# One semaphore for both readers of a set's banks, counts held in registers, and tails projected before the sum

### What does this kernel compute?

```
h = concat([patches @ W_tok.T + b_tok, txt], axis=1)          # 32 x 164 x 256
h = h + causal_attention(layernorm(h), W_Q, W_K, W_V)
x = layernorm(h)
q, k, v = split_heads(x @ W_qkv)                                # 16 heads of 16
sim = mean over heads of cos(q_g, q[:, 5:]); sim scaled to 0..1 over all; pos = sim > 0.9
logits = q @ k.T / 4
x_pos, x_neg = attention over (5 registers + tokens with pos), over (5 registers + the others)
out = registers: (x_pos + x_neg) / 2; token: that of its own class
h = h + out @ W_proj + b_proj
```

### What was edited?

Each set gets a semaphore `freed[i]`, which both its maximum and its exponential increase; TensorE, and GpSimd's `negate`, wait for that one count. The semaphores of the copied products, the normalized rows and the residuals are split, one for each part. `Held` keeps each count that TensorE computes from the loop's variable in a register, so that equal counts are computed once. Waits that an earlier wait of TensorE implies are dropped. The first part of the projection, the tails, waits for ScalarE's copy and no longer for GpSimd's sum, which does not write the tails.

```diff
+class Held:
+    def __init__(self, eng):
+        self.eng, self.kept = eng, {}
+
+    def __call__(self, count):
+        if isinstance(count, int):
+            return count
+        key = count.min_val, count.max_val
+        if key not in self.kept:
+            self.kept[key] = self.eng.snap(count)
+        return self.kept[key]
...
+        freed = [sem(f"freed{i}") for i in range(NSETS)]
+        os_ready = [sem(f"os_ready{G}") for G in range(2)]
+        on_ready = [sem(f"on_ready{i}") for i in range(2)]
+        out_ready = [sem(f"out_ready{i}") for i in range(3)]
...
+        def freed_after(n):
+
+            return 2 * n if not isinstance(n, int) else min(n + 1, B) + max(n - 1, 0)
...
             def negate(n, k, half):
 
-                pool.wait_ge(s["a_max"], NG * n + NG)
+                pool.wait_ge(freed[NG - 1], freed_after(n))
...
-            def waits_a(i, n, k, half):
-                if i == 0:
-                    pe.wait_ge(ld_stack[k], half * 128 + 128)
-                    if isinstance(n, int) and n < HEAD:
-                        pe.wait_ge(ld_head[n], 64)
-                need(pe, s["a_max"], NG * n + i - 1)
-                pe.sem_inc(s["pe_turn"], 1)
-
-            def waits_b(i, n, k, half):
-                if i == 0:
-                    pe.wait_ge(ld_shift[k], half * 64 + 64)
-                    if isinstance(n, int) and n == 0:
-                        pe.wait_ge(s["b_clear"], 4)
-                need(pe, s["e_ready"], NG * n + i - 1)
-                pe.sem_inc(s["pe_turn"], 1)
+            held = Held(pe)
+
+            def queries_loaded(n, k, half):
+                pe.wait_ge(ld_stack[k], held(half * 128 + 128))
+                if isinstance(n, int) and n < HEAD:
+                    pe.wait_ge(ld_head[n], 64)
+
+            def shift_loaded(n, k, half):
+                pe.wait_ge(ld_shift[k], held(half * 64 + 64))
+                if isinstance(n, int) and n == 0:
+                    pe.wait_ge(s["b_clear"], 4)
+
+            def banks_free(i, n):
+
+                if not isinstance(n, int) or n > 0 or i >= 2:
+                    pe.wait_ge(freed[(i - 2) % NG], held(freed_after(n if i >= 2 else n - 1)))
+                    pe.sem_inc(s["pe_turn"], 1)
...
                     has_b = not isinstance(n, int) or n >= 2
-                    if has_b:
-                        waits_b(i, older[0], older[2], older[1])
-                    waits_a(i, n, k, half)
+                    if i == 0:
+                        if has_b:
+                            shift_loaded(older[0], older[2], older[1])
+                        queries_loaded(n, k, half)
+                        pe.sem_inc(s["pe_turn"], 1)
+                    banks_free(i, n)
...
-                    if G == 0:
-                        pe.wait_ge(s["vm_ready"], 3 * n + 3)
-                    need(pe, s["os_ready"], 2 * n + G)
-                    pe.wait_ge(s["e_ready"], NG * n + 4 * G + 4)
-                    pe.sem_inc(s["pe_turn"], 1)
+
+
+                    if G == 1:
+                        if isinstance(n, int) and n == B - 1:
+                            pe.wait_ge(freed[NG - 1], freed_after(n + 2))
+                        pe.wait_ge(os_ready[0], held(n + 1))
+                        pe.sem_inc(s["pe_turn"], 1)
...
             def c1_first(n, k, half):
 
-                pe.wait_ge(s["os_ready"], 2 * n + 2)
-
-                need(pe, s["out_ready"], 3 * pair_of(n, half, k) + k % 2)
-                need(pe, s["of_copied"], n)
+
+                if k % 2 == 0:
+                    need(pe, out_ready[2], held(pair_of(n, half, k)))
+                else:
+                    pe.wait_ge(out_ready[0], held(pair_of(n, half, k) + 1))
+                pe.wait_ge(os_ready[1], held(n + 1))
...
-                    if part < 2:
-                        pe.wait_ge(s["of_ready"], n + 1)
+
+                    pe.wait_ge(s["of_copied" if part == 0 else "of_ready"], held(n + 1))
...
-                    nc.scalar.activation(em[:, i, :], pB[i % 2][:, 0:3 * TQ], ACT.Exp).then_inc(s["e_ready"], 1)
+                    nc.scalar.activation(em[:, i, :], pB[i % 2][:, 0:3 * TQ], ACT.Exp).then_inc(freed[i], 1)
...
-                              AX_X, ALU.max).then_inc(s["a_max"], 1)
+                              AX_X, ALU.max).then_inc(freed[i], 1)
```

More of the change, by code:

```diff
@@ L949, in second_phase @@
         HEAD = 4
-        names = ("set_up dve_set_up a_done a_max mh_ready mt_done mt_evac b_done b_clear e_ready pv_done os_ready c1_done rd_ready on_ready "
-                 "c2_done of_copied of_ready vm_set vm_ready pool_turn f_done hb_ready out_ready pe_turn").split()
+        names = ("set_up dve_set_up a_done mh_ready mt_done mt_evac b_done b_clear pv_done c1_done rd_ready "
+                 "c2_done of_copied of_ready vm_set vm_ready pool_turn f_done hb_ready pe_turn").split()
         s = {n: sem(n) for n in names}
+        freed = [sem(f"freed{i}") for i in range(NSETS)]
+        os_ready = [sem(f"os_ready{G}") for G in range(2)]
+        on_ready = [sem(f"on_ready{i}") for i in range(2)]
+        out_ready = [sem(f"out_ready{i}") for i in range(3)]
         ld_head = [sem(f"ld_head{j}") for j in range(HEAD)]
@@ L1023, in biased @@
                 p = pair_of(n, half, k)
-                need(pool, s["out_ready"], 3 * p)
+                need(pool, out_ready[2], p)
                 pool.tensor_tensor(hb[:, 0:2, :], h0[:, bass.ds(p * 2, 2), :], bp[:, :].rearrange("p (a d) -> p a d", a=1).broadcast_to([P, 2, D]),
@@ L1087, in store_out @@
                 pp = k // 2
-                sp.wait_ge(s["out_ready"], 3 * p + 3)
+                sp.wait_ge(out_ready[2], p + 1)
                 sp.dma_start(out[bass.ds(p * 2, 2), 0:P, :].rearrange("b t d -> t b d"), ot[pp][:, 0:2, :]).then_inc(st_out[pp], 16)
@@ L1199, in emit @@
                     n = B - 2 + m
-                    waits_b(i, n, n % 4, n // 4)
+                    if i == 0:
+                        shift_loaded(n, n % 4, n // 4)
+                    banks_free(i, n + 2)
                     for u in range(3):
@@ L1230, in max_rows @@
             def max_rows(n, k, half):
-                pe.wait_ge(s["mh_ready"], n + 1)
                 if k % 2 == 0:
-                    need(pe, s["out_ready"], 3 * (pair_of(n, half, k) - 2) + 2)
+                    need(pe, out_ready[1], held(pair_of(n, half, k) - 1))
+                pe.wait_ge(s["mh_ready"], held(n + 1))
                 pe.transpose(pM16[0:3 * NSETS, 0:P], mh[k % 2][:, :], ident16[:, :]).then_inc(s["mt_done"], 1)
             def c1_first(n, k, half):
-                pe.wait_ge(s["os_ready"], 2 * n + 2)
-                need(pe, s["out_ready"], 3 * pair_of(n, half, k) + k % 2)
-                need(pe, s["of_copied"], n)
+                if k % 2 == 0:
[3 more added lines that the diff above has]
+                pe.wait_ge(os_ready[1], held(n + 1))
                 for a in range(4):
@@ L1247, in c1_tail @@
             def c1_tail(n, k, half):
-                pe.wait_ge(s["mt_evac"], upto(n + 3, B))
+                pe.wait_ge(s["mt_evac"], held(upto(n + 3, B)))
                 pe.sem_inc(s["pe_turn"], 1)
@@ L1254, in c2 @@
             def c2(n, k, half):
-                pe.wait_ge(s["on_ready"], 2 * n + 2)
+                pe.wait_ge(on_ready[1], held(n + 1))
                 for c in range(KC):
@@ L1324, in emit @@
                     nc.scalar.activation(os_[:, 2 * G:2 * G + 2, :], pO[:, :, G * TQ:G * TQ + P], ACT.Copy)
-                    nc.scalar.activation(ost[:, :, GAP * G:GAP * G + QTAIL], pO[:, :, G * TQ + P:(G + 1) * TQ], ACT.Copy).then_inc(s["os_ready"], 1)
+                    nc.scalar.activation(ost[:, :, GAP * G:GAP * G + QTAIL], pO[:, :, G * TQ + P:(G + 1) * TQ], ACT.Copy).then_inc(os_ready[G], 1)
                 return emit
@@ L1419, in emit @@
                                              in1=rd[0:r, i, 0:heads].rearrange("p (h a) -> p h a", a=1).broadcast_to([r, heads, DH]),
-                                             op0=ALU.mult, op1=ALU.mult).then_inc(s["on_ready"], 1)
+                                             op0=ALU.mult, op1=ALU.mult).then_inc(on_ready[i], 1)
                 return emit
@@ L1431, in emit @@
                     if part == 1:
-                        dve.tensor_tensor(ot[pp][0:PT, 2, :], pX[0:PT, 1, 0:D], hb[0:PT, 2, :], ALU.add).then_inc(s["out_ready"], 1)
+                        dve.tensor_tensor(ot[pp][0:PT, 2, :], pX[0:PT, 1, 0:D], hb[0:PT, 2, :], ALU.add).then_inc(out_ready[1], 1)
                     else:
                         j = part // 2
-                        dve.tensor_tensor(ot[pp][:, j, :], pX[:, 0, j * D:(j + 1) * D], hb[:, j, :], ALU.add).then_inc(s["out_ready"], 1)
+                        dve.tensor_tensor(ot[pp][:, j, :], pX[:, 0, j * D:(j + 1) * D], hb[:, j, :], ALU.add).then_inc(out_ready[part], 1)
                 return emit
```

### What did one profiled run look like?

One profiled execution on the slowest core, in us unless ns is written; L12 is line 12 of the kernel. 1 busy time (PEld: TensorE's weight loads), 2 busy tenths in 40 slices (PEclk: granted clock), 3 DMA queues, 4 the chain that ended last, 5 costly groups with the idle time before them and its releaser, 6 DMA issues.

```text
span 618.7 us, 24466 instructions
## 1 busy us (share of the span) xinstructions
PE 563.4 (91%) x8641; PEld 385.4 (62%) x8641; DVE 417.7 (68%) x1084; ACT 331.9 (54%) x859; POOL 139.5 (23%) x348
## 2 busy tenths in 40 slices
PE   4767899999999999978997999999999999999995
PEld 3655677777776777656774655555555555555552
DVE  0246778888888888873155677777777777777731
ACT  0015355656565565553325566666667666666671
POOL 4010111221121122310202133223322233322320
PEclk9978999999999999998997699999999999999997
DMA  7741155444554533469211132233322233322100
GB/s 229 210 141 48 54 94 87 96 89 105 103 98 96 117 73 72 108 143 122 42 15 27 49 89 83 81 92 91 84 68 78 80 91 87 83 84 77 57 25 23
DMA packets 67370, 53.94 MB, mean 87 GB/s; under 512 B 44568, under 2 KB 56728, under 8 KB 67320
## 3 DMA queue, kind: packets, MB, share of 16 engines
q1 hardware_dynamic: 67320, 53.27, 36.8%
HBM read 30.19 MB, written 18.19 MB: 78 GB/s over the span
## 4 chain that ended last, share of the span: by engine, by line
PE 75%; DVE 9%; ACT 5%; issue 5%; POOL 2%; DMA 2%; SPq 1%; DVEq 0%; POOLq 0%; ACTq 0%
PE pO L1227 13%; PE pP L484 11%; PE pB L1175 9%; PE pX L1280 9%; PE pX L1244 3%; PE pP L454 3%; PE pV L484 3%; PE pS L484 3%; PE pB L167 3%; PE pO L167 3%; PE pT L491 3%; ACT of L1330 2%; PE pX L1258 2%; PE pA L1175 2%; DVE x L800 2%
## 5 line engine op out<-in xcount | busy, mean ns | idle before, releaser
L1396 DVE TENSOR_REDUCE mx<-pA 128x3 f32<-128x492 f32 x256 | 159.4, 664 | 77.9 <-PE pA L1175 77.7
L1336 ACT ACTIVATE em<-pB 128x507 f32<-128x507 f32 x256 | 142.0, 592 | 34.7 <-PE pB L1175 34.4
L1175 PE MATMUL pB<-early 51*64 51x169 f16 (+1 forms) x1536 | 92.3, 243 | 5.7 <-DVE mx L1396 2.2
L1175 PE MATMUL pA<-early 50*64 50x164 f16 (+1 forms) x1536 | 90.2, 241 | 0.0
L1227 PE MATMUL pO<-em,vm 128*32 128x169 f32 (+1 forms) x2048 | 81.6, 322 | 0.0
L1175 PEld LDWEIGHTS pB<-early 51*64 51x64 f16 (+1 forms) x1536 | 55.8, 104 | 38.9 <-issue 30.2
L1280 PE MATMUL pX<-wp,of 128*128 128x256 f32 (+2 forms) x256 | 56.4, 413 | 12.7 <-POOL of L1044 12.7
L484 PE MATMUL pP<-x2t,wqk 128*128 128x328 f16 x384 | 59.9, 306 | 4.2 <-DVE x2t L848 2.7
L1227 PEld LDWEIGHTS pO<-em,vm 128*32 128x32 f32 (+1 forms) x2048 | 40.9, 109 | 31.5 <-issue 24.8
L1175 PEld LDWEIGHTS pA<-early 50*64 50x64 f16 (+1 forms) x1536 | 52.5, 105 | 1.7 <-issue 1.7
L484 PEld LDWEIGHTS pP<-x2t,wqk 128*128 128x128 f16 x384 | 35.7, 98 | 25.4 <-issue 5.5
(11 more groups left out here) (174 smaller groups left out, 1004.5 us busy)
## 6 DMA issues: line engine op xcount, KB each, us to landing
q_stack<-qhl SPq DMA_DIRECT2D x64, 84.5 KB, 3.5
k_stack<-khl SPq DMA_DIRECT2D x64, 82.0 KB, 5.1
early<-k_stack SPq DMA_DIRECT2D x64, 82.0 KB
early<-q_stack SPq DMA_DIRECT2D x56, 89.8 KB
vall<-x2t SPq DMA_DIRECT2D x15, 328.0 KB, 4.8
out<-ot SPq DMA_DIRECT2D x16, 256.0 KB
early<-xt SPq DMA_DIRECT2D x9, 384.0 KB, 3.7
h<-txt SPq DMA_DIRECT2D x16, 184.0 KB
```

What stands on the lines that cost most here:

```text
L1175: mm = pe.matmul(bank[c][GAP * m:GAP * m + w, u * rw:(u + 1) * rw], left[k][at:at + rows, slot * lw + c0:slot * lw + c0 + w], right[k][at: ...
L1336: nc.scalar.activation(em[:, i, :], pB[i % 2][:, 0:3 * TQ], ACT.Exp).then_inc(s["e_ready"], 1)
L1396: dve.tensor_reduce(mx[k % 2][:, 3 * first:3 * first + 3], pA[first % 2][:, 0:3 * T].rearrange("p (u t) -> p u t", t=T), AX_X, ALU.max).th ...
```

### How fast was the old version?

| | before |
|---|---|
| time, median of 3 (lowest, highest) | 619.62 us (618.3, 620.17) |
| profiled execution, its time | 620.52 us |
| its span | 618.7 us |
| TensorE busy | 563.4 us (91%) |
| VectorE busy | 417.7 us (68%) |
| ScalarE busy | 331.9 us (54%) |
| GpSimd busy | 139.5 us (23%) |
| share of TensorE in the chain that ended last | 75% |
| share of "issue" in that chain | 5% |

### What was predicted before the run?

The prediction took TensorE to bound the second phase. From 619.6 us it took 6 for the tails and 6 for waits and counts, and gave 2 back: about 610 us, between 601 and 617.

### Did it help?

Change in run time: -1.1%.

The kernel takes 612.38 us (610.24 to 615.57), against 619.62 us before: a ratio of 0.989 with a 95% interval from 0.9844 to 0.9937, so it is faster by 7.2 us. The profiled execution took 612.12 us, against 620.52 us before.

The account below looks back on a forecast made before the run.

Parts of the forecast that it names:

- TensorE bounds the phase: Second phase, where all of the change lies: TensorE is busy 28.34 of 30 us from 420 to 450 us.
- The tails save 0.4 us in each of 16 samples, 6 us: Odd samples' projection: tails released by ScalarE's copy, not GpSimd, begin about 0.4 us earlier; 16 x 0.4 = 6 us.
- Waits and counts save 6 us, 0.2 us a sample: Ahead of each set on TensorE: a quarter to a third of 45.8 us "issue" idle is real delay, half removed: 6 us.
- Holding the counts: Ahead of each set on TensorE: held counts replace computed ones, within the 6 us for waits and counts; no separate size.
- 2 us given back: Second phase: faster TensorE meets the maxima sooner, and each joint semaphore waits for the later reader; costs 2 us.
- The slower way: Loop passes: costlier held counts and GpSimd's late negation add 0.3 us a sample over 30 samples, 623 us; chance of slower 0.06.

### Why was the prediction right on the time and wrong on half of its terms?

Below, a *value group* is a block of 32 products with the values, two for each sample. The *short stretch* is the time from a sample's second value group to the first of the next, the *long* one that from its first to its second. The tails' projection stands in the long stretch of every other sample, called odd.

**The main cause.** About half of the gain, 3.5 to 4.6 of the 7.2 us, comes from register instructions that no longer stand between two waits on TensorE's sequencer, where the trace lists waits and the computing of counts. Before, one running count served eight sets of logits, so that each set needed a number of its own, and the second number was computed after the first wait. With a semaphore of its own for each set and reader, and nothing else changed, the kernel before fell from 619.88 to 615.28 us, a ratio of 0.9937 (0.991 to 0.9965), and the register instructions on the sequencer from 512 to 272. With such a register put between two waits of the changed kernel, it took 619.1 us, where the same kernel with the two waits and held counts took 615.56 us. Most of the rest, some 3 us, comes with one wait in place of two (615.56 to 612.38 us, by ratios whose intervals overlap). In the odd sample's long stretch that shows only when the tails do not wait for the sum. The split of the other semaphores was not tried alone.

**TensorE bounds the phase: right.** The forecast took idle TensorE for the thing to win, and the span fell by 8.4 us at a busy time that fell by 0.9 us.

**The tails save 0.4 us in each of 16 samples, 6 us: wrong.** The projection did begin 0.4 us earlier. But with that alone the kernel took 618.37 us against 619.24 us, a ratio of 0.9978 (0.9954 to 1.0002), and the odd sample's long stretch went from 5.28 to 5.27 us. The step that failed is the one from idle time that ends with GpSimd to time gained: 3.58 us after the value group ScalarE ends the exponential that frees the bank of the second set of logits behind the tails, and it does so whether the tails wait or not. TensorE then stood idle there. Only with one wait in place of two does that set follow the exponential by 0.14 us and not 0.30 us; that makes 0.16 us in an odd sample, by an estimate 2.5 us in 16. With the tails held back in the changed kernel, the stretch is 5.28 us again; but that kernel took 612.23 us against 612.38 us, so that no time on record shows the 2.5 us.

**Waits and counts save 6 us, 0.2 us a sample: right in kind, and short in size.** With the tails still waiting for the sum and all else of the change in place, the kernel took 612.23 us against 619.24 us: 7.0 us less, with what was given back already taken off, where the forecast had 6 - 2 = 4 us. The short stretch, in which no tail stands, fell by 0.198 us, about the 0.2 us that the forecast gave to the whole sample; the long stretches gained as well. The 6 us were a share of the "issue" idle of the weight loads (idle time for which no wait is shown), with half of it taken away. That idle hardly fell in sum (45.8 to 42.5 us), as much of it lies under running matmuls, so it was no measure of what could be won. The clue was a second set that began late though its bank was free: in the trace of before, at 457.09 us, 0.34 us after the maxima had ended; in the changed kernel the same set follows by 0.14 us (maxima ended at 453.87, set at 454.01).

**Holding the counts was thought part of it: not shown to matter.** Counts that are equal are computed once without it, as the kernel before with a semaphore for each set and reader shows. With one register computed ahead of a single wait, the changed kernel took 611.0 us and 3.55 us for the short stretch, no more than with held counts. With one ahead of two waits the short stretch took 3.58 us, as with two waits and held counts. With one between the waits it took 0.09 us more (3.67 us).

The Trainium skill, Perfetto Trace Analysis, section Sequencer Loop, says that the sequencer pushes an engine's instruction into a queue, where it waits for its semaphore, and starts a control instruction itself. Its section Sequencer-only Instruction (DRAIN, etc) puts the wait of such an instruction ahead of the sequencer's next fetch. By that rule a register instruction between two waits runs only when the first is met and holds up the second, and one ahead of both can run before; the traces agree (3.67 against 3.58 us for the short stretch), though none shows the queue itself.

**2 us given back: the mechanism came, its size is open.** The forecast expected TensorE to meet the maxima sooner. It does at the eighth set of a sample. VectorE's maxima that free its bank, the seventh set and the eighth, in the changed kernel:

```profile
454.96 1.24 DVE L1435 TENSOR_REDUCE mx<-pA 128x3 f32<-128x492 f32 x2
...
455.97 0.26 PE L1205 MATMUL pB<-early 51*64 51x169 f16 x2
...
456.35 0.26 PE L1205 MATMUL pB<-early 51*64 51x169 f16 x2
```

The eighth set begins 0.15 us after the maxima and 0.38 us after the seventh; before, it came 0.25 us after the seventh (459.07 and 459.32 us). By an estimate that is 0.13 us a sample, some 4 us in 31 samples; no run took it away alone. The trace also shows one wait of 1.15 us for the load of the shift rows, which the kernel before did not have. What made that load late was not tried.

**The slower way did not come.** It had the held counts cost more than the dropped waits, and GpSimd's negation make the transpose of the maxima late. The negation does start later, 3.80 us after the value group instead of 3.59 us, since it now waits for the exponential; the short stretches that hold this transpose are shorter by 0.2 us all the same.

So the time, 612.38 us against 610, came from terms that missed in opposite directions, which is luck: for the tails 6 us, where they measured 0.9 us alone, not clear of noise; for waits and counts, less the 2 us given back, 4 us, where 7.0 us were measured.

### What carries over to other kernels?

Idle time that ends with a releaser is a gain only up to the next wait behind it: look at what the engine would meet next, and when that is met today. When several waits stand ahead of a matmul, count what the sequencer does between them; semaphores whose counts are equal from set to set take that arithmetic away, and the reader that ends last should not have another wait and an increment behind it. In a loop, the starts of one repeated block, taken from each other, show hundredths of a microsecond, where single runs of the changed kernel lie up to 5 us apart (610.24 to 615.57 us).

### What was not expected of the hardware?

Where a register instruction stands mattered more than how many there are. A set with one register ahead of its wait, or ahead of both, cost nothing in the short stretch, and one behind the first wait cost 0.09 us for the four sets of that stretch. Two kernels with two waits a set and 272 register instructions each on TensorE's sequencer took 615.0 us with the count ahead of both waits and 619.1 us with it between them; with 332, but a single wait, the kernel took 611.0 us. The number did count where one stood between the waits: in the kernel before, apart from two early samples, the short stretch took 3.69 to 3.70 us with 8 or 9 register instructions in it, and 3.76 to 3.78 us with 12 or 13. There a set could begin late with its banks free long before: set 3 of a sample began at 455.41 us, 0.61 us after the maxima on its bank had ended (453.55 + 1.25 us), and 0.40 us after set 2; in the kernel after it is 0.25 us after set 2 (452.12 and 452.37).

And the order of two waits mattered: with two waits and held counts, a set followed by 0.30 us when the first wait was met last. When the second was, it followed by 0.14 us: a set at 491.20 us, with the maxima ended at 491.06 us and the exponential 1.2 us before the set. With a single wait it was 0.14 us as well.
